# Where ScalarE copies turned probabilities out of PSUM: before or after the next head's first exponential

### What does this kernel compute?

```python
scores = jnp.einsum('bhqd,bhkd->bhqk', Q, K) / jnp.sqrt(jnp.asarray(D_KV, x.dtype))
causal = jnp.tril(jnp.ones((s, s), bool))
scores = jnp.where(causal, scores, jnp.asarray(-jnp.inf, scores.dtype))
attn = jax.nn.softmax(scores, axis=-1)
out = jnp.einsum('bhqk,bhkd->bhqd', attn, V)
```

### What does the change do?

In ScalarE's loop over the heads, the copy of the bank of values (every fourth head) and the copy of the turned probabilities of the head two back are issued before the first unit's exponential of the current head. The wait for the whole of the head two back to be turned stays ahead of that exponential.

```diff
             for h in range(HEADS):
-                if h >= 2:
-                    e.wait_ge(s_turn, b * (3 * HEADS) + 3 * (h - 1))
-                exponentials(h, 0)
                 if h >= 10 and h % 4 == 2:
                     attn_out(e, b, (h - 10) // 4)
                 if h >= 2:
                     probs_out(h - 2)
+                    e.wait_ge(s_turn, b * (3 * HEADS) + 3 * (h - 1))
+                exponentials(h, 0)
                 exponentials(h, 1)
                 exponentials(h, 2)
             probs_out(HEADS - 2)
```

### What does the profiler show before the change?

One profiled execution on the slowest core, in us unless ns is written; L12 is line 12 of the kernel. 1 busy time (PEld: TensorE's weight loads), 2 busy tenths in 40 slices (PEclk: granted clock), 3 DMA queues, 4 the chain that ended last, 5 costly groups with the idle time before them and its releaser, 6 DMA issues.

```text
span 2237.7 us, 40029 instructions
## 1 busy us (share of the span) xinstructions
PE 1946.3 (87%) x12083; PEld 1546.0 (69%) x12083; DVE 1644.2 (73%) x3846; ACT 1395.6 (62%) x3599; POOL 975.5 (44%) x1025
## 2 busy tenths in 40 slices
PE   5787879777895669999899998999989998799995
PEld 5555555547673558888787887788877887477772
DVE  4666666665345679999899998999989997754444
ACT  1464545552341558888878888778887887245550
POOL 0121212121672114544355664566654666077550
PEclk8898989895898779999999999999999999899998
DMA  4157575759334124444334553445543552645557
GB/s 129 45 181 311 196 296 205 306 205 411 108 104 145 35 99 148 150 149 152 130 128 150 178 169 122 136 151 168 169 136 128 168 165 76 215 138 176 158 148 277
DMA packets 143439, 372.57 MB, mean 166 GB/s; under 512 B 22112, under 2 KB 67552, under 8 KB 140928
## 3 DMA queue, kind: packets, MB, share of 16 engines
q1 hardware_dynamic: 128016, 328.36, 42.8%
q0 software_dynamic: 15216, 41.67, 5.5%
HBM read 232.68 MB, written 137.27 MB: 165 GB/s over the span
## 4 chain that ended last, share of the span: by engine, by line
PE 64%; DVE 16%; ACT 9%; issue 4%; DMA 3%; POOL 1%; SPq 1%; POOLq 0%; DVEq 0%; ACTq 0%
PE bank L2168 12%; PE bank L2224 7%; PE bank L2605 5%; PE bank L2196 5%; DVE cv L2335 3%; PE bank L795 3%; PE bank L2217 3%; PE bank L2209 3%; PE bank L2642 2%; PE bank L1094 2%; ACT l_mat L2259 2%; PE bank L2182 2%; PE bank L779 2%; PE bank L1123 2%; PE bank L2191 1%
## 5 line engine op out<-in xcount | busy, mean ns | idle before, releaser
L2168 PE MATMUL bank<-h_hi,wi 128*128 128x512 f32 x1024 | 404.3, 436 | 1.3 <-ACTq L151 1.3
L2259 ACT ACTIVATE l_mat<-l_mat,cum_tok 128x128 f32<-128x128 f32 x1024 | 315.0, 423 | 0.0
L2335 DVE SCALAR_TENSOR_TENSOR cv<-bank,cw,cv 128x511 f32<-128x511 f32 (+2 forms) x384 | 287.2, 748 | 32.1 <-ACT cv L2265 12.7
L2388 POOL TENSOR_TENSOR xdec<-xdt,dec_tok 128x384 f32<-128x384 f32 x128 | 108.0, 844 | 393.3 <-DVE xdt L2325 360.1
L2403 POOL TENSOR_TENSOR yg<-yd,sgt 128x512 f32<-128x512 f32 x128 | 227.5, 1778 | 46.2 <-DVE yd L2342 46.2
L2224 PE MATMUL bank<-wo,yg 128*128 128x256 f32 x1024 | 242.4, 380 | 1.5 <-POOL yg L2403 1.5
L2168 PEld LDWEIGHTS bank<-h_hi,wi 128*128 128x128 f32 x1024 | 196.0, 191 | 62.6 <-issue 24.1
L2168 PE MATMUL bank<-h_lo,wi 128*128 128x512 f32 x512 | 203.5, 398 | 0.0
L2224 PEld LDWEIGHTS bank<-wo,yg 128*128 128x128 f32 x1024 | 184.8, 190 | 21.9 <-POOL yg L2403 1.9
L2396 POOL TENSOR_TENSOR gates<-gates,sq 128x512 f32<-128x512 f32 x128 | 164.2, 1283 | 70.9 <-ACT sq L2276 70.8
L2250 ACT ACTIVATE y_off<-bank,e_tok 128x64 f32<-128x64 f32 x768 | 171.4, 324 | 10.7 <-PE bank L2217 10.6
(11 more groups left out here) (416 smaller groups left out, 4562.8 us busy)
## 6 DMA issues: line engine op xcount, KB each, us to landing
sorted_rows<-blank SPq DMA_DIRECT2D x16, 4644.0 KB, 32.0
wi<-in_weights_split SPq DMA_DIRECT2D x128, 512.0 KB, 3.9
l_mat<-running_sums SPq DMA_DIRECT2D x128, 512.0 KB, 4.9
experts_got<-chosen_rows SPq DMA_DIRECT2D x32, 512.0 KB, 9.1
wo<-out_weights_normed SPq DMA_DIRECT2D x128, 128.0 KB
experts_xt<-sorted_rows SPq DMA_DIRECT2D x127, 129.0 KB, 2.3
w_raw<-in_wi SPq DMA_DIRECT2D x32, 256.0 KB, 2.6
in_weights_split<-w_hi SPq DMA_DIRECT2D x32, 256.0 KB, 2.9
```

Source lines behind the costliest of these rows:

```text
L2168: mm = e.matmul(dst[:, :], l, r[:, k, tok], start=(n == 0), stop=(n == 3 * KD - 1))
L2259: last = e.activation(part, part, ACT.Relu, bias=cum_tok[:, c, hh, bass.ds(w.g, 1)], scale=-1.0)
L2335: e.scalar_tensor_tensor(out=cv[:, w.two, n:SEQ], in0=PSX[w.two][:, 0:SEQ - n], scalar=cw[:, bass.ds(w.f, 1), TAPS - 1 - n], in1=cv[:, w.t ...
```

### What were the times without the change?

| what | value |
|---|---|
| time, median of 3 runs | 2230.75 us (2229.9 to 2236.74) |
| the profiled execution | 2239.68 us |
| its span in the profile | 2237.7 us |
| TensorE matmul busy | 1946.3 us (87%) |
| TensorE weight loads busy | 1546.0 us (69%) |
| VectorE busy | 1644.2 us (73%) |
| ScalarE busy | 1395.6 us (62%) |
| GpSimd busy | 975.5 us (44%) |
| head loop of the first group, 96.0 to 160.5 | 64.5 us: TensorE 56.28, VectorE 43.80, ScalarE 40.53, GpSimd 22.29 us busy |
| mean granted TensorE clock in that loop | 0.95 of full speed |

### What was expected?

The prediction took a round trip through ScalarE's copy to bound attention's head loop; group gains of 6.0 + 5.6 + 4.3 = 15.9 us, none in the fourth, less about 2, gave 14 us: 2217 us, range 2209 to 2227.

### What happened to the run time?

New time over old: 0.9953, so close to no change.

The changed kernel takes 2222.64 us (median of 6 runs, 2220.26 to 2226.65) against 2232.2 us of the kernel before (6 runs): ratio 0.9953, 95% interval 0.9937 to 0.997, or 9.6 us less. The profiled execution took 2226.65 us; like that of the kernel before (2239.68 us) it is longer than the median of its kernel, by 4.0 and 7.5 us, so the difference of two traces is not the difference of the medians.

What follows compares the result with a forecast made beforehand.

Steps and rivals of the forecast that it cites:

- The loop is bound by a round trip, and the copy stands in it by program order only.: Attention's head loop: the copy needs neither maximum nor exponential; moving it into ScalarE's 1.25 us idle time shortens the round trip.
- Of 8.3 us of waiting per group, 6 are kept, because another loop of scores, maximum and exponential binds next.: Head loop: of TensorE's 33.3 us waiting on the copy, 8.3 per group, 6 are saved; the next loop takes about 2.8.
- The meeting with GpSimd caps the gain at its slack of about 6 us per group.: End of head loops: GpSimd's weight splitting caps the gain at slacks of 6.3, about 5.6 and 4.3 us in groups one to three.
- The fourth group's gain is lost behind the blank writes.: After the fourth loop: blank writes start only after the last split tile, later transfers queue behind them, so no gain.
- Less about 2 us, because earlier loops run into the previous group's blank writes.: Head loops starting earlier meet the previous group's blank writes; about 2 us taken off the 15.9 us sum.
- The sum.: Whole kernel: 6.0 + 5.6 + 4.3 = 15.9 us, less about 2, gives a gain of 14 us, 2217 us.
- The slowdown that was feared: Head loop: the copy, waiting for the turned bank, delays the exponential 0.47 us in most of 56 heads: 2257 us; slower 0.04.

### Why was the prediction right, and where its sum was not?

The main cause: the change takes ScalarE's copy of the turned probabilities out of the round trip that paced the head loop, and the four loops of attention become 21.4 us shorter in the traces. Only 9.6 us of that reach the end, because GpSimd's weight splitting and its transfers, which share the loop and did not get faster, become what the groups wait for. With GpSimd left out of the meeting behind the loop and the last 4 of the 16 blank writes made later, in both kernels, the same change took 22.0 us off (2257.12 to 2235.15 us). A faster clock is not the cause: from a group's start to the end of its loop the mean granted clock fell from 0.95 to between 0.89 and 0.92.

- *The loop is bound by a round trip, and the copy stands in it by program order only.* Right. An early head took 3.52 us: transposes, scores of the next head, maximum, exponential, copy, transposes. ScalarE idled 1.25 us for the maximum while the bank that it was to copy lay ready. With the copy first, the head takes 2.68 us, and TensorE's 33.3 us of waiting on that copy are gone. The Trainium skill (TensorE: Matmul & The Clock Gate, section "Architectural detail: the array is 16× 32×32, not 1× 128×128") says that ScalarE's and VectorE's queues are strictly first in, first out. The trace agrees: an instruction that was ready stood for over 1 us behind one that was not.

- *Of 8.3 us of waiting per group, 6 are kept, because another loop of scores, maximum and exponential binds next.* Right in kind, a little high: 4.9, 4.1, 5.9 and 6.6 us per group, 5.4 on average. What binds next is only in part that loop: TensorE does wait more for exponentials before it scores the next head (24.6 us in all against 11.7 before), and 2.68 us lies near the 2.8 us that it was put at. But TensorE's matmuls now show 57.35 of 59.05 us busy in the first group's loop, against 56.50 of 63.93 before, so at the clock granted there its own work leaves under 2 us to gain. No run separates the two.

- *The meeting with GpSimd caps the gain at its slack of about 6 us per group.* Right: three loops end with TensorE waiting for GpSimd, 6.27, 1.90 and 5.91 us, where none waited before. Freeing the meeting is worth 7.7 us once the last blank writes are moved (2242.88 to 2235.15), and 0.4 us with them in place (2222.64 to 2222.24).

- *The fourth group's gain is lost behind the blank writes.* Right. Its loop got 6.6 us shorter, and the time from its start to the rows of the experts grew by 0.9 us (142.10 to 143.01).

- *Less about 2 us, because earlier loops run into the previous group's blank writes.* This is the term that was mis-sized. In the profiled execution the first group gave 6.7 us (start to next start, 109.29 to 102.59) and the third 4.0, but the second, put at a gain of 5.6, lost 4.3 us (109.21 to 113.54). Of these 9.9 us, 1.5 are a loop that gained less, 5.4 are TensorE held at the meeting, and 3.0 are the stretch from the meeting to the next group, which ran at a granted clock of 0.88 instead of 0.92. TensorE was held because GpSimd's eight tiles took 65.8 us instead of 59.1: started 9.3 us sooner, they met the first group's blank writes still running. GpSimd's timeline of the changed kernel:

```profile
195.77 1.13 POOL L864 CAST w_hi<-w_raw 128x512 fp32r<-128x512 f32 x1 [43.69 <-ACTq L151]
...
207.69 0.61 POOL L864 CAST w_hi<-w_raw 128x512 fp32r<-128x512 f32 x1 [8.66 <-DMA out_weights_normed<-w_out]
...
224.75 0.61 POOL L864 CAST w_hi<-w_raw 128x512 fp32r<-128x512 f32 x1 [6.67 <-DMA out_weights_normed<-w_out]
...
258.86 0.61 POOL L864 CAST w_hi<-w_raw 128x512 fp32r<-128x512 f32 x1 [7.40 <-DMA out_weights_normed<-w_out]
```

  The second tile follows the first after 11.92 us; before it was 8.26. The transfers show the same: from issue to landing the two loads of a tile took 5.0 and 6.5 us between 195 and 208 us, at 321 GB/s on average, and 2.7 us each before. That explains some 3.7 us; the fourth and the eighth tile lost about 2 us each (waits of 6.67 and 7.40 us where 4.9 is usual), and waits of that length stood in the kernel before too, at other tiles, where nobody waited for GpSimd. What lengthens those was not tested, and it is partly chance: in another execution with the same instructions up to the fourth group (the kernel with only the last blank writes moved) the second tile came after 11.39 us, the eight tiles took 61.7 us, and the second group gained 2.6 us instead of losing 4.3. The Trainium skill (DMA: Bandwidth & Descriptors, section "Queues, rings and completion order") states that each DMA engine takes the descriptors of a ring in order. The trace agrees: the rows of the experts, 512 KB a transfer, took a median 28.6 us from issue to landing behind blank writes and weights.

- *The sum.* 14 us were forecast and 9.6 measured. In the trace of the changed kernel the first three groups give 6.7 - 4.3 + 4.0 and the fourth -0.9, 5.4 us by the unrounded times; in that other execution the first three give 13.1 where 6.3 stand here. The measured 9.6 is a median over executions and need not add up from either. The forecast left out the stretch behind the meeting altogether. That its total came as near as it did is in part luck: the first three groups were put at 15.9 us before the 2 us were taken off, and the two executions fall short of that by 9.6 and 2.8 us. The slowdown that was feared, the copy waiting for the bank and holding up the exponential, did not come: in the head shown the exponential follows the copy at once, 0.66 us behind its start, and ScalarE's waiting for maxima fell from 79.9 to 53.7 us.

What stays open: what lengthens single tiles of GpSimd by 2 us, and so how much of the second group's loss a further execution would show.

### What carries over to other kernels?

On an engine that runs its program in order, put the instruction whose input is ready ahead of the one that waits; here that shortened a head from 3.52 to 2.68 us without touching any work. Then look at who shares the loop: here a background chain with 4 to 6 us of slack per group held back a loop that got faster by 4 to 7 us, and the chain, started sooner, met the transfers of the group before. Price such a collision from the transfers' end (four blank writes of 4644 KB, 19 MB in all, run for an estimated 46 us at the 410 GB/s of these traces), not by a small deduction. And compare a stage of two traces with a third execution of the same code before explaining a few microseconds: here one group took 106.6 us or 113.5 with the same instructions.

### What did the hardware show that was not expected?

TensorE's clock stayed low longer at the entry of the head loop when the loop was faster. Windows of 2 us in the second group (window, length, busy time of TensorE's matmuls, its weight loads, VectorE, ScalarE and GpSimd, granted clock, DMA share, GB/s); before:

```profile
207.00:209.00 2.00, 1.33 (x4) 0.71 (x5) 1.54 (x4) 1.47 (x5) 1.34 (x2) 0.50 0.00 0
...
211.00:213.00 2.00, 2.00 (x9) 1.23 (x7) 0.64 (x2) 0.95 (x3) 0.00 (x0) 0.60 0.83 305
213.00:215.00 2.00, 1.29 (x9) 0.85 (x9) 1.98 (x6) 1.19 (x3) 1.67 (x3) 1.00 0.00 0
```

and after:

```profile
198.00:200.00 2.00, 1.16 (x4) 0.84 (x5) 0.84 (x2) 1.73 (x4) 1.04 (x1) 0.50 1.02 415
...
208.00:210.00 2.00, 2.00 (x10) 1.61 (x10) 1.60 (x4) 0.69 (x1) 2.00 (x3) 0.50 0.00 0
210.00:212.00 2.00, 2.00 (x9) 1.44 (x7) 1.10 (x3) 1.69 (x4) 0.45 (x1) 0.59 0.29 42
212.00:214.00 2.00, 2.00 (x17) 1.69 (x16) 1.71 (x5) 0.69 (x1) 0.00 (x0) 1.00 0.96 357
```

Before, the clock is at 0.50 (1.2 GHz) from 207 and back at 1.00 from 213; after, at 0.50 from 198 and back from 212. TensorE had idled at the loop's entry ahead of both (2.28 us in the changed kernel) and was busy for most of the slow stretch. At that level the ten transposes of a head took 2.34 us instead of 1.26, and a head 4.55 us instead of 2.68. The second group, at full clock only 16 us behind its start (195.77 to 212), is the one whose loop gained least (4.1 us); the first and the third, at 1.00 some 13 and 12 us behind theirs, gained 4.9 and 5.9, and the fourth, at 1.00 from 424, 9 us behind its start, gained most (6.6 us). Before, it was 7 to 8 us. Why it rises later was not tested.

A set of copies from memory to memory, 4 of 4644 KB each, cost the kernel before more in the expert stage (about 22 us behind the first gather) than it freed ahead of it (5.4 us at most, 3.1 of them ahead of the first loop). Beside them the experts' gathers took a median 6.1 us from issue to landing, against 2.9 in the kernel before.
